# First query tile's attention scores in two products instead of three, and the loop over two batches written out

**Profiler page.** One profiled execution on the slowest core, in us unless ns is written; L12 is line 12 of the kernel. 1 busy time (PEld: TensorE's weight loads), 2 busy tenths in 40 slices (PEclk: granted clock), 3 DMA queues, 4 the chain that ended last, 5 costly groups with the idle time before them and its releaser, 6 DMA issues.

```text
span 2617.1 us, 40239 instructions
## 1 busy us (share of the span) xinstructions
PE 2586.8 (99%) x12873; PEld 2152.1 (82%) x12873; DVE 1585.6 (61%) x4192; ACT 1157.8 (44%) x2579; POOL 156.4 (6%) x82
## 2 busy tenths in 40 slices
PE   7999999999999999999999999999999999999999
PEld 4888888888888888888888888888888888887887
DVE  5676776666666665556666565556566655546543
ACT  4566665553445443333445443333444443335441
POOL 0211122220000000000000000000000000000122
PEclk9999999999999999999999999999999999999999
DMA  8766676649534454347444454347454556546221
GB/s 324 267 218 247 242 265 241 232 162 350 183 137 172 176 185 147 116 148 271 170 147 158 179 182 161 120 146 272 177 202 173 202 195 223 184 171 258 97 81 57
DMA packets 156312, 499.78 MB, mean 191 GB/s; under 512 B 15088, under 2 KB 39984, under 8 KB 154672
## 3 DMA queue, kind: packets, MB, share of 16 engines
q1 hardware_dynamic: 151744, 482.23, 50.3%
q10 hardware_dynamic: 4464, 16.25, 1.6%
HBM read 376.76 MB, written 121.67 MB: 190 GB/s over the span
## 4 chain that ended last, share of the span: by engine, by line
PE 86%; issue 10%; POOL 1%; DMA 1%; DVE 1%; ACT 1%; SPq 0%; DVEq 0%; POOLq 0%; ACTq 0%
PE bank L675 26%; PE bank L677 26%; PE bank L676 26%; PE bank L740 4%; POOL w_q_lo L631 1%; DMA wm<-in_wmod 1%; PE bank L1677 1%; PE bank L251 0%; PE bank L768 0%; POOL w_v_lo L631 0%; PE bank L696 0%; PE bank L1718 0%; PE bank L1690 0%; PE bank L1691 0%; DMA stage<-in_wk 0%
## 5 line engine op out<-in xcount | busy, mean ns | idle before, releaser
L675 PE MATMUL bank<-w_o_hi,qo_hi 128*128 128x512 f32 x1024 | 411.3, 402 | 0.8 <-DVE acc L1129 0.7
L675 PE MATMUL bank<-hT_hi,w_q_hi 128*128 128x512 f32 x1024 | 400.6, 391 | 0.3 <-DVE swapped L1106 0.2
L677 PE MATMUL bank<-w_o_hi,qo_lo 128*128 128x512 f32 x1024 | 400.2, 391 | 0.0
L676 PE MATMUL bank<-w_o_lo,qo_hi 128*128 128x512 f32 x1024 | 399.0, 390 | 0.0
L676 PE MATMUL bank<-hT_lo,w_q_hi 128*128 128x512 f32 x1024 | 398.6, 389 | 0.0
L677 PE MATMUL bank<-hT_hi,w_q_lo 128*128 128x512 f32 x1024 | 398.5, 389 | 0.0
L915 ACT ACTIVATE prob<-prob,nbias 128x384 f32<-128x384 f32 (+2 forms) x512 | 273.5, 534 | 124.3 <-DVE nbias L1142 113.2
L1142 DVE CUSTOM_DVE_ANT_0 prob<-bank,mask_t 128x384 f32<-128x384 f32 (+2 forms) x512 | 232.5, 455 | 138.6 <-PE bank L677 78.0
L1009 ACT ACTIVATE pT_hi<-bank 128x384 fp32r<-128x384 f32 (+2 forms) x512 | 205.9, 409 | 243.5 <-PE bank L740 239.2
L1105 DVE TENSOR_TENSOR rotated<-bank,cos_t 128x512 f32<-128x512 f32 x160 | 110.6, 692 | 292.5 <-ACT swapped L898 290.2
L1172 DVE TENSOR_TENSOR pT_lo<-bank,pT_hi 128x384 fp32r<-128x384 f32 (+2 forms) x512 | 229.7, 449 | 91.2 <-ACT pT_hi L1009 77.1
(11 more groups left out here) (211 smaller groups left out, 4543.0 us busy)
## 6 DMA issues: line engine op xcount, KB each, us to landing
w_q_hi<-w_q_hi_scratch SPq DMA_DIRECT2D x96, 512.0 KB, 8.3
w_q_lo<-w_q_lo_scratch SPq DMA_DIRECT2D x96, 512.0 KB, 8.9
w_o_hi<-w_o_hi_scratch SPq DMA_DIRECT2D x96, 512.0 KB, 7.7
w_o_lo<-w_o_lo_scratch SPq DMA_DIRECT2D x96, 512.0 KB, 8.4
stage<-in_wq SPq DMA_DIRECT2D x32, 512.0 KB, 5.9
stage<-in_wo SPq DMA_DIRECT2D x32, 512.0 KB, 5.2
w_q_hi_scratch<-w_q_hi SPq DMA_DIRECT2D x32, 512.0 KB, 6.4
w_q_lo_scratch<-w_q_lo SPq DMA_DIRECT2D x32, 512.0 KB, 7.0
```

What stands on the lines that cost most here:

```text
L675: eng.matmul(o, st[0], mv_[0], start=start, stop=False)
L676: eng.matmul(o, st[0], mv_[1], start=False, stop=False)
L677: return eng.matmul(o, st[1], mv_[0], start=False, stop=stop)
```

**Starting point.**

| | before |
|---|---|
| time, median of 3 runs (us) | 2620.82 (2619.69 to 2621.32) |
| time of the profiled execution (us) | 2618.85 |
| its span (us) | 2617.1 |
| TensorE busy (PE) | 2586.8 us, 99% |
| VectorE busy (DVE) | 1585.6 us, 61% |
| ScalarE busy (ACT) | 1157.8 us, 44% |
| GpSimd busy (POOL) | 156.4 us, 6% |
| TensorE clock granted | 0.999 of full speed |

**Task.**

```python
h = _layernorm(x) * (1 + ca) + sa
q, k, v = h @ wq, h @ wk, h @ wv          # split into heads
q, k = _rope(q, pos), _rope(k, pos)
scores = jnp.einsum('bqhgd,bshd->bhgqs', qg, k) * sm_scale
allowed = (j <= i) & (j > i - SLIDING_WINDOW)
scores = jnp.where(allowed, scores, neg)
attn = jax.nn.softmax(scores, axis=-1)
out = jnp.einsum('bhgqs,bshd->bqhgd', attn, v)
x = x + ga * (out @ wo)
```

**Patch.** The hi and lo tiles of the key become one buffer of 4 + 4 + 1 tiles, the last of which is filled with zeros once. For the first query tile, q's hi tile is multiplied with [key hi | key lo] (256 columns), and q's lo tile with [key hi | zeros]. The two halves of the bank are then added on VectorE together with the mask, by one addition into the probability tile, and the masked reduction takes that as its second operand. The loops over batches 1 and 2 of four engines are unrolled in the program text; a spare tile of 128 columns is set aside in the second phase.

```diff
 def p0_dve(eng):
     eng.memset(cT[:], 0.0).then_inc(s_sil, 1)
+    eng.wait_ge(s_sil, 1)
+    eng.tensor_copy(kt_all[:, 2 * QT, :], cT[:, 0:4, :].rearrange("p k b -> p (k b)")).then_inc(s_zero, 1)
 def p0_pe(eng):
     eng.wait_ge(s_id, 16)
+    eng.wait_ge(s_zero, 1)
...
-        kt_ = split_pair(p1, "kt_", [P, SEQ])
+        kt_all = sb(p1, "kt_all", [P, 2 * QT + 1, P], F32R)
+        kt_ = tuple(kt_all[:, z * QT:(z + 1) * QT, :].rearrange("p t k -> p (t k)") for z in range(2))
...
 def pe_scores(eng, n, u):
-            cols = max(P * len(kts), FAST_N)
+            cols = P * len(kts)
+            if i == 0:
+                q_hi, q_lo = sl(qo, lambda q: q[:, h, 0:P])
+                pair = SBANK[u % 3][:, 0:2 * P].rearrange("p (z k) -> p z k", k=P)
+                eng.matmul(pair, q_hi, kt_all[:, 0:QT + 1:QT, :], start=True, stop=False)
+                eng.matmul(pair, q_lo, kt_all[:, 0:2 * QT + 1:2 * QT, :], start=False, stop=True).then_inc(s_S, 1)
+                return
             mm3(eng, SBANK[u % 3][:, 0:cols], sl(qo, lambda q: q[:, h, i * P:(i + 1) * P]),
                 sl(kt_, lambda k: k[:, kts[0] * P:kts[0] * P + cols]), True, True).then_inc(s_S, 1)
...
 def p1_sp / p1_pe / p1_act / p1_dve
-            with eng.Fori(1, last) as b:
+            for b in range(1, last):
...
 def dve_mask(eng, n, u):
-            plain(eng.tensor_tensor_reduce(prob[:, u % GQ, 0:w], SBANK[u % 3][:, 0:w], mask_t[:, 3 * P - w:3 * P], -SCALE, FAR,
+            add = mask_t[:, 3 * P - w:3 * P]
+            if u < GQ:
+                add = prob[:, u, 0:P]
+                eng.tensor_tensor(add, SBANK[u % 3][:, P:2 * P], mask_t[:, 2 * P:3 * P], ALU.add).then_inc(s_m0, 1)
+                eng.wait_ge(s_m0, GQ * n + u + 1)
+            plain(eng.tensor_tensor_reduce(prob[:, u % GQ, 0:w], SBANK[u % 3][:, 0:w], add, -SCALE, FAR,
                                      ALU.add, ALU.min, nbias[:, u:u + 1])).then_inc(s_msk, 1)
```

More of the change, by code:

```diff
@@ L378, in adaln_block @@
         s_vt = sem("s_vt"); s_vh = sem("s_vh"); s_v = sem("s_v")
-        s_S = sem("s_S"); s_msk = sem("s_msk"); s_exp = sem("s_exp"); s_rl = sem("s_rl"); s_nrm = [sem(f"s_nrm{h}") for h in range(GQ)]
+        s_S = sem("s_S"); s_m0 = sem("s_m0"); s_zero = sem("s_zero"); s_msk = sem("s_msk"); s_exp = sem("s_exp"); s_rl = sem("s_rl"); s_nrm = [sem(f"s_nrm{h}") for h in range(GQ)]
         s_T = sem("s_T"); s_pth = sem("s_pth"); s_ptl = sem("s_ptl"); s_pv = sem("s_pv"); s_oh = sem("s_oh"); s_ol = sem("s_ol")
@@ L904, in act_rope @@
             between()
-            dst = kt_[0][:] if r == 0 else qo[0][:, r - 1, :]
+            dst = kt_[0] if r == 0 else qo[0][:, r - 1, :]
             eng.wait_ge(s_ra, 5 * n + r + 1)
@@ L1119, in dve_rope @@
             eng.wait_ge(s_ra, 5 * n + r + 1)
-            hi, lo = (kt_[0][:], kt_[1][:]) if r == 0 else (qo[0][:, r - 1, :], qo[1][:, r - 1, :])
+            hi, lo = kt_ if r == 0 else (qo[0][:, r - 1, :], qo[1][:, r - 1, :])
             eng.tensor_tensor(lo, rotated[slot][:], hi.bitcast(F32), ALU.subtract).then_inc(s_qk, 1)
@@ L1348, in adaln_block @@
         h2_lo = [None] * 4 + [sb(p2, f"h2_lo{k}", [P, SEQ], F32R) for k in range(4, KT)]
+        sb(p2, "spare", [P, P])
         aT_hi = sb(p2, "aT_hi", [P, KT, E * R], F32R)
```

**Outcome.** New time over old: 0.996, so close to no change.

| | before | after |
|---|---|---|
| time, median (us) | 2620.12 (2619.69 to 2621.32, 6 runs) | 2609.82 (2609.53 to 2611.2, 6 runs) |
| span of the profiled execution (us) | 2617.1 | 2608.0 |
| TensorE busy (us) | 2586.8 | 2572.3 |
| VectorE busy (us) | 1585.6 | 1616.8 |

The ratio is 0.996 with a 95% interval of 0.9951 to 0.997: 10.3 us, or 0.4%, faster. First the span and part 1 of the page after: busy us (share of the span) xinstructions.

A forecast was written before the change was run, and what follows sets the result against it. The prediction took TensorE to bound the kernel, its matmuls following almost without a gap. Its sum was 2620.8 - 15 (products) + 4.5 (waits given back) = 2610 us, expected range 2605 to 2617 us.

The forecast's parts named there:

- Two products instead of three are worth 128 x 0.117 = 15 us: First query tile's scores, 128 units: dropping one of three 256-column products takes 15 us off TensorE's path.
- VectorE's addition with its wait takes 0.35 us: Each first-tile unit: VectorE's added 128x128 addition takes an estimated 0.3 us, 0.35 us with the wait on its result.
- The delay of the first two units is absorbed by VectorE's idle time before the third: Between first-tile units: VectorE's 1.02 us idle before the third unit's reduction largely absorbs the first two units' delay.
- Behind it the first normalisation would end about when TensorE wants it, so every group waits 0.1 to 0.2 us, there or at the fourth unit's scores: First transpose or fourth unit's scores: the 0.6 us margin is used up; TensorE waits 0.1 to 0.2 us in 32 groups.
- Additions give back 3 to 6 us, the first batch most: Waits over all 32 groups return 3 to 6 us, most in the first batch, where VectorE also splits weights.
- The written-out loops change nothing: Unrolled batch loops: no effect on the time, since no wait of TensorE stands at a loop's end.
- Slower, if each group waits 0.6 us (2625 us): Additions ahead of the transposes: 32 x 0.6 = 19 us lost against 15 us won, about 2625 us; slower by over 0.2%: 0.07.

**Why the prediction was right, and where a step of it missed.**

The changed kernel took 2609.8 us, against a forecast of 2610 us (2605 to 2617 us). The main cause of the gain is the one forecast: TensorE is the limit from the second batch on, and one of three 256-column products in 128 units is gone. With VectorE's additions left out as well, 23 groups behind the first batch came 13.81 us shorter in all, of which the written-out loops account for 2.5 us, and ordinary groups were 0.5 us shorter each. But that the sum came out so near is partly luck, since errors cancelled. In what follows each kernel is compared with the kernel before as it was timed beside it: 2620.12 us beside the changed kernel, 2621.51 us beside the four experiments.

- *Two products instead of three are worth 128 x 0.117 = 15 us.* The price of one product was right: in an ordinary group of the trace after, the products of the first tile start 0.11 to 0.12 us apart, and such a group is 0.4 to 0.5 us shorter. TensorE's busy time fell by 14.5 us. The sum was too high: with the additions left out the kernel gained 16.9 us, of which 4.6 us are the written-out loops, so the products were worth about 12.3 us. The shortfall is in the first batch, which gave 1.0 to 3.1 us instead of 4.2 us. TensorE still waited 3.7 us there for the input of transposes, once for 1.00 us behind a weight chunk for which ScalarE had waited 1.74 us on its DMA; that this is where the shortfall went is argued, not shown.
- *VectorE's addition with its wait takes 0.35 us.* A term mis-sized by a quarter: the reduction starts 0.41 to 0.44 us after the addition does. The addition itself was 0.289 us (0.3 us estimated). (The Trainium skill, "VectorE: DVE Perf Modes", section "The DRAIN you can't avoid", says that the pause between two operations of VectorE does not make it safe to read what the one before wrote, and names a semaphore between them as one remedy. The wait on the addition is such a semaphore; the traces show what the pair costs with it, and no run here leaves it out.)
- *The delay of the first two units is absorbed by VectorE's idle time before the third.* This held: in an ordinary group that idle time of 1.02 us shrank to 0.43 us.
- *Behind it the first normalisation would end about when TensorE wants it, so every group waits 0.1 to 0.2 us, there or at the fourth unit's scores.* This step failed. In an ordinary group the profile shows no such wait, and from the second batch on the additions cost 2.0 us in all, under 0.1 us per group. The forecast moved the normalisation by the addition's delay but left out that the third unit's scores, on which it hangs, also come earlier by the products already saved ahead of them. Measured, the lead of the normalisation's start over the transpose shrank from 0.87 us to 0.54 us. Waits at the fourth unit's scores, for the last query head's lo tile, came in only four groups: 0.47 us in the first batch, and 0.32 us ahead of the last group of each later batch.
- *Additions give back 3 to 6 us, the first batch most.* The place was right, the size a little too low. With the additions taken out of the changed kernel it gained 16.9 us instead of 10.3 us, so they cost 6.6 us. (Counted from the kernel with the additions in but the loop put back, 2615.4 us, it is 6.2 to 8.4 us, by what one takes off for the loop.) Some 4 to 6 us of it fall up to the first group of the second batch. There VectorE also has weight chunks to split, and in the third group of the kernel before its normalisation was only just in time. These rows are of the third group, before: the normalisations, and the transpose that needs the first of them.

```profile
222.36 0.48 DVE L1152 TENSOR_SCALAR prob<-prob,rrow 128x128 f32<-128x128 f32 x2
...
222.69 0.33 PE L740 MATMUL bank<-ident_t,prob 128*128 128x128 f32 x1
```

And the same pair of rows of the same group after the change:

```profile
223.52 0.48 DVE L1168 TENSOR_SCALAR prob<-prob,rrow 128x128 f32<-128x128 f32 x2
...
223.86 0.33 PE L751 MATMUL bank<-ident_t,prob 128*128 128x128 f32 x1 [1.31 <-DVE prob L1168]
```

  The lead is 0.33 us in the first and 0.34 us in the second, where the transpose follows as soon as its input is there. So there was no slack before in this group. The wait of 1.31 us is the size of three additions of 0.43 us ahead of it.
- *The written-out loops change nothing.* This failed too. With nothing but the loops written out the kernel before took 2616.96 us against 2621.51 us, which is 4.6 us less (1.6 to 6.3 us in the interval), and from the second batch on its trace is 2.5 us shorter. At the loop's edge ScalarE and VectorE had each stood still for 2.6 us without any wait that the profile shows. The forecast had looked for a wait of TensorE at the edge and counted none (there is one of 0.29 us); the gap was on the engines that feed it.
- *Slower, if each group waits 0.6 us (2625 us).* That did not come: with the additions alone added to the kernel before, the kernel took 2625.2 us against 2621.5 us, and ordinary groups kept their length to 0.05 us.

Put together: the products give about 12.3 us, the written-out loops 4.6 us, and the additions take 6.6 us, which makes 10.3 us, against the forecast's 15 - 4.5 = 10.5 us. So the products were put 2.7 us too high and the give-back 2.1 us too low, and the loops' 4.6 us, which had not been counted, made up for it. These three terms are differences of measured times, chosen so that they add up to the whole; one kernel that was not used for them tests them. With the two products and the additions but the loop put back they give 12.3 - 6.6 = 5.7 us, and 6.1 us were measured. The measured gains have 95% intervals of 7.9 to 12.8 us (changed kernel), 12.8 to 19.9 us (without additions) and 1.6 to 6.3 us (loops alone), so the three terms are good to a few us only. Their signs are clear: the additions, put alone into the kernel before, made it slower by 3.7 us (1.8 to 6.6 us in the interval).

What stays open: where the loops' gain lies beyond the 2.5 us that the traces locate from the second batch on. By the times some 2 us more fall into the first batch, which runs the same statements either way, and there single traces differ by as much. What the engines do in the 2.6 us at the loop's edge is not shown by any row, only that the time is gone when the jump is.

**What to carry to other kernels.**

Work taken off the limiting engine counts only in stretches where that engine is the limit: look at the lead of the feeding engine in each kind of stretch, not in one ordinary group. When an operation is added ahead of a chain, price it as the distance to the start of the operation that waits for it, and shift the whole chain in time, with what comes earlier as well. A loop's edge is read on all engines, not only on the busiest: idle time put down to "issue" there is what writing the loop out can remove.

**What the runs showed of the hardware.**

- A matmul whose moving operand is two blocks of 128 columns, 4 or 8 tiles apart, starts as soon after the one before it as one with 256 columns in a row: 0.11 to 0.12 us.
- An addition of 128 columns on VectorE took 0.289 us, but the reduction that waits for its result started 0.41 to 0.44 us after it did.
- Jumping back in the outer loop left VectorE and ScalarE idle for 2.6 us each in the kernel before (2.25 and 2.31 us in the changed kernel with the loop put back), and nothing with the loop written out. (The Trainium skill, "Advanced Engine Details and Errata", section "Control Flow Timing", gives about 51 ns for an unconditional branch and 108 ns for a comparing one; the gap measured here is over twenty times the larger of these, so by these figures the branch alone does not account for it.)
